# Reordering the setup and the weight preparation of a one-core adaLN transformer block

## The edit

- The positional halves are stored once the early buffers are free, and loaded group by group before SyncE issues the first store of queries and keys; before, they were loaded behind it.
- The ones rows of KS are written by ScalarE (a copy of a broadcast constant) in place of a GpSimd memset, under a semaphore of their own.
- The weight quantiser drops its integer step that isolates the exponent: ScalarE writes the magnitude times 2^22 rounded to bf16 to a buffer of its own, and two VectorE operations finish it in place. Chunk 0 is normalised by GpSimd.
- Bias tables 1 and 2 are issued later by ScalarE, behind the evacuation of queries and keys and of the values.
- Both centring steps of image 1 go from VectorE to ScalarE; its modulation by GpSimd goes into the lead, and its second statistics behind unit 6.
- Weight transposes begin at unit 3 of the lead, two a unit, and the evacuation alternates between two buffers (OT and QF).

```diff
--- before.py
+++ after.py
...
@@ -180,7 +181,7 @@
         ptf = PT[:, :, :, :].rearrange("p a h n -> p (a h n)")
-        w_help = [ptf[:, i * GU:(i + 1) * GU] for i in range(2)]
+        w_lift = [ptf[:, i * GU // 2:(i + 1) * GU // 2].bitcast(BF16) for i in range(3)]
         w_am, w_ns, w_sc, w_in = ([ptf[:, 2 * GU + (3 * i + n) * 2 * FI:2 * GU + (3 * i + n + 1) * 2 * FI]
...
@@ -404,7 +405,7 @@
-        WEIGHTS_AT = {0: (0,), 1: (1,), 2: (2, 3), 3: (4,), 4: (5,), 5: (6,), 6: (7,), 7: (8,)}
+        WEIGHTS_AT = {3: (0, 1), 4: (2, 3), 5: (4, 5), 6: (6, 7), 7: (8,)}
@@ -469,12 +470,27 @@
                 sp.dma_start(dst, pairs).then_inc(done, 16)
-            sp.wait_ge(consts_made, 3)
+            sp.wait_ge(su_ready, 14)
             for g in range(NG):
                 sp.wait_ge(pos_lo, g + 1)
                 sp.dma_start(pos_d[g].rearrange("a s p n -> (s p) a n"), POSHL[g]).then_inc(pos_stored[g], 16)
             mod_rows_next(1)
+            def pos_in(table, lo, side, part):
+                size = DH * HG * S
+                src = bass.AP(tensor=pos_d.tensor, offset=2 * size * part + size * side,
+                              ap=[[HG * S, DH], [4 * size, NG], [1, HG * S]])
+                sp.dma_start(table[lo:lo + DH].rearrange("p (g h) n -> p g (h n)", g=NG), src).then_inc(pos_loaded, 16)
+            sp.wait_ge(ones_made, 1)
+            for g in range(NG):
+                sp.wait_ge(pos_stored[g], 16)
+            for g in range(NG):
+                pairs_in(QS, 64, pos_d, g, 0, 0, 1, pos_loaded)
+                pairs_in(KS, 64, pos_d, g, 1, 0, 0, pos_loaded)
+            pos_in(QS, 96, 0, 0)
+            pos_in(KS, 96, 1, 1)
@@ -489,21 +505,6 @@
             for g in range(2):
                 qk_out(0, g)
-            def pos_in(table, lo, side, part):
...
@@ -662,7 +664,7 @@
                 nc.gpsimd.tensor_tensor(rs[:, :], ve[:, :], half[:, :], ALU.pow).then_inc(ln_rs, 1)
                 if centred:
-                    pool.wait_ge(ln_neg, n - 3)
+                    pool.wait_ge(ln_neg, n - 1)
                     pool.wait_ge(ln_rs, n + 1)
@@ -732,48 +734,48 @@
                 pool.wait_ge(w_stepped, n + 1)
-                nc.gpsimd.tensor_tensor(blocks(w_chunk[n]), blocks(w_help[n % 2]), spread(w_ns[n], 2 * FI), ALU.mult)\
+                nc.gpsimd.tensor_tensor(blocks(w_chunk[n]), blocks(w_chunk[n]), spread(w_ns[n], 2 * FI), ALU.mult)\
                     .then_inc(w_rounded, 1)
+            rstd(0)
             for kc in range(KC):
                 pool.wait_ge(su_evac, 2 * kc + 2)
                 nc.gpsimd.tensor_tensor(WT[:, 1, kc, :], WTF[:, kc, :], WT[:, 0, kc, :], ALU.subtract).then_inc(wt_low, 1)
-            rstd(0)
             for t in range(QT):
                 if t not in POOL0_SKIPS:
                     modulate(0, t)
-            pool.wait_ge(ln_h, QT)
-            pool.wait_ge(su_ready, 14)
-            nc.gpsimd.memset(KS[96:128, :, :].bitcast(F32), TWO_ONES).then_inc(consts_made, 1)
-            pool.wait_ge(consts_made, 3)
+            pool.wait_ge(w_scaled, 1)
+            nc.gpsimd.tensor_tensor(blocks(w_chunk[0]), blocks(w_chunk[0]), spread(w_in[0], 2 * FI), ALU.mult)\
+                .then_inc(w_normed, 1)
             rstd(1)
             for kc in range(KC):
                 first_x_low(kc, kc)
             for g in range(2):
                 qk_low(0, g, FIRST.index(f"p{g}"))
-            scale_weights(0)
-            rstd(2)
+            rstd(2, (ln_xn, QT))
             for g in range(2, NG):
                 qk_low(0, g, FIRST.index(f"p{g}"))
-            scale_weights(1)
-            scale_weights(2)
-            for t in range(QT):
-                modulate(1, t)
-            rstd(3)
+            for n in range(3):
+                scale_weights(n)
             def low_weights(n):
                 pool.wait_ge(w_full, n + 1)
                 kc, n = divmod(n, 3)
                 cols = slice(S * n, min(GU, S * n + S))
-                nc.gpsimd.tensor_tensor(WGU[:, 1, kc, cols], OT[:, 0:cols.stop - cols.start], WGU[:, 0, kc, cols],
+                full = (OT, QF)[(3 * kc + n) % 2]
+                nc.gpsimd.tensor_tensor(WGU[:, 1, kc, cols], full[:, 0:cols.stop - cols.start], WGU[:, 0, kc, cols],
                                         ALU.subtract).then_inc(w_low, 1)
             for u in range(LEAD):
-                for n in WEIGHTS_AT[u]:
+                for n in WEIGHTS_AT.get(u, ()):
                     if n < 6:
                         low_weights(n)
+                    if n < QT:
+                        modulate(1, n)
+                if u == 6:
+                    rstd(3, (ln_xhat, 2 * QT))
                 if u % QT == QT - 1:
@@ -940,9 +942,7 @@
                 act.wait_ge(w_normed, n + 1)
-                if n >= 2:
-                    act.wait_ge(w_rounded, n - 1)
-                nc.scalar.activation(w_help[n % 2], w_chunk[n], ACT.Copy, scale=MAGIC).then_inc(w_lifted, 1)
+                nc.scalar.activation(w_lift[n], w_chunk[n], ACT.Abs, scale=MAGIC).then_inc(w_lifted, 1)
@@ -1001,25 +1001,37 @@
+            def centre_in(src, n, cols, done):
+                act.wait_ge(ln_nm, n + 1)
+                for t in cols:
+                    nc.scalar.activation(Xn[:, t, :], src[:, t, :], ACT.Identity, scale=rs[:, t:t + 1],
+                                         bias=nm[:, t:t + 1]).then_inc(done, 1)
             max_tables(2)
-            bias_tables(1)
             lift_weights(0)
+            act.wait_ge(su_ready, 14)
+            act.wait_ge(consts_made, 2)
+            nc.scalar.activation(KS[96:128, :, :].rearrange("p h n -> p (h n)").bitcast(F32),
+                                 two_ones[96:128, :].broadcast_to([32, H * S // 2]), ACT.Copy).then_inc(ones_made, 1)
             act.wait_ge(wt_low, KC)
             for kc in range(KC):
                 evac_xT(0, kc, kc, first_bank(kc))
             max_tables(3)
-            bias_tables(2)
             for g in range(NG):
                 idx = FIRST.index(f"p{g}")
                 evac_qk(0, g, idx, first_bank(idx))
-                if g == 1:
+                if g == 0:
                     lift_weights(1)
                     lift_weights(2)
+            bias_tables(1)
             for g in (2, 3):
                 act.wait_ge(pos_stored[g], 16)
             for n in range(2):
                 idx = FIRST.index(f"v{n}")
                 evac_v(0, n, idx, first_bank(idx))
+            bias_tables(2)
+            centre_in(X, 0, range(QT), ln_xhat)
             bias_tables(3)
@@ -1030,12 +1042,14 @@
                 b = PS[:, 3 + n % 4, :]
                 if n < 6:
-                    if n:
-                        act.wait_ge(w_low, n)
+                    act.wait_ge(split_lo, NG)
+                    if n > 1:
+                        act.wait_ge(w_low, n - 1)
+                    full = (OT, QF)[n % 2]
                     kc, k = divmod(n, 3)
                     w = min(GU - S * k, S)
                     nc.scalar.activation(WGU[:, 0, kc, S * k:S * k + w], b[:, 0:w], ACT.Copy, scale=WLIFT)
-                    nc.scalar.activation(OT[:, 0:w], b[:, 0:w], ACT.Copy, scale=WLIFT).then_inc(w_full, 1)
+                    nc.scalar.activation(full[:, 0:w], b[:, 0:w], ACT.Copy, scale=WLIFT).then_inc(w_full, 1)
                     return
@@ -1051,6 +1065,7 @@
                 if u % QT == QT - 1:
                     evac_m(0, u // QT, FIRST.index(f"m{u // QT}"))
+            centre_in(Xn, 1, range(QT), ln_xn)
@@ -1068,17 +1083,10 @@
                 nc.scalar.activation(middle(u % QT)[:, j - 1, :], psT[:, 2, :], ACT.Copy).then_inc(st_copied, 1)
-            def centre_in(src, n, cols, done):
-                act.wait_ge(ln_nm, n + 1)
...
@@ -1296,33 +1304,36 @@
                 dve.wait_ge(wq_step, steps_done[0])
-            def block_scales(n):
-                step_done(nc.vector.tensor_reduce(w_am[n], blocks(w_chunk[n]), AX.X, ALU.max, apply_absolute_value=True))
+            def block_scales(n, reduced=False):
+                if not reduced:
+                    step_done(nc.vector.tensor_reduce(w_am[n], blocks(w_chunk[n]), AX.X, ALU.max,
+                                                      apply_absolute_value=True))
                 nc.vector.tensor_scalar(w_ns[n], w_am[n], -1.0 / 6.0, -1e-12, ALU.mult, ALU.min)
                 step_done(nc.vector.tensor_scalar(w_sc[n], w_am[n], TIE / 6.0, 1e-12, ALU.mult, ALU.max))
-                step_done(nc.vector.reciprocal(w_in[n], w_sc[n]))
+                nc.vector.reciprocal(w_in[n], w_sc[n]).then_inc(w_scaled, 1)
+                dve.wait_ge(w_scaled, n + 1)
             def normalise_weights(n):
                 nc.vector.tensor_tensor(blocks(w_chunk[n]), blocks(w_chunk[n]), spread(w_in[n], 2 * FI), ALU.mult)\
                     .then_inc(w_normed, 1)
             def step_weights(n):
-                cc, xr = w_help[n % 2], w_chunk[n]
                 dve.wait_ge(w_lifted, n + 1)
```

(59 more changed lines are left out.)

## The program it belongs to

```python
h = _layernorm(x) * (1 + ca) + sa                    # sa, ca, ga, sb, cb, gb from silu(c) @ wmod
# attention: xn = layernorm(h) * gamma + beta; tok = xn @ w_tok.T; pos = pe @ w_pos.T
attn = (einsum('bqhd,bkhd->bhqk', tok_q, tok_k) + pos_attn[None]) / scale + bias_table[rel]
x = x + ga * (softmax(attn) @ tok_v)
h = _layernorm(x) * (1 + cb) + sb

def fp4_quant_dequant(x):                            # blocks of 16 along the last dim
    scale = maximum(max(abs(xb)) / 6.0, 1e-12)
    idx = searchsorted(_MID, abs(xb / scale))        # grid 0 .5 1 1.5 2 3 4 6
    return _GRID[idx] * sign(xb) * scale

def fp4_linear(x, w):
    return einsum('bsk,nk->bsn', fp4_quant_dequant(x), fp4_quant_dequant(w))
x = x + gb * fp4_linear(silu(fp4_linear(h, w_gate)) * fp4_linear(h, w_up), w_down)
```

## The kernel as it stood

| | |
|---|---|
| time, median of 3 runs | 917.2 us (915.84 to 917.45) |
| profiled execution | 921.33 us, span 919.5 us |
| busy: PE, DVE, ACT, POOL | 814.1, 819.0, 643.6, 642.0 us (89%, 89%, 70%, 70%) |
| mean DMA rate | 84 GB/s; in the first four of 40 slices 304, 276, 272, 200 GB/s |
| chain that ended last | PE 57%, ACT 15%, issue 8%, DVE 6% |

### Profiler output for the unedited kernel

The page is one execution under the profiler, slowest core; times in us unless marked ns, Lnnn a source line. Parts: engine busy times, 40 slices in busy tenths (PEclk is TensorE's granted clock), DMA queues, the critical chain, the costliest instruction groups (busy, mean ns, idle before and its releaser), DMA issues.

```text
span 919.5 us, 15522 instructions
## 1 busy us (share of the span) xinstructions
PE 814.1 (89%) x4084; PEld 356.8 (39%) x4084; DVE 819.0 (89%) x2130; ACT 643.6 (70%) x1256; POOL 642.0 (70%) x685
## 2 busy tenths in 40 slices
PE   3644899989989989989989989988889999999997
PEld 1222333333333333323323333322246666666665
DVE  3799899989999999999988979997789999999984
ACT  3342699899899899899898898885644444454442
POOL 2357587987887887888887887673366666666662
PEclk9976899999999999999999999997989999999999
DMA  9887212122232132132132112220021112221301
GB/s 304 276 272 200 65 36 81 59 87 72 60 95 70 44 113 71 36 116 65 46 108 67 53 56 78 58 87 13 7 75 58 60 57 87 63 67 45 93 28 37
DMA packets 58263, 77.33 MB, mean 84 GB/s; under 512 B 8168, under 2 KB 48752, under 8 KB 58176
## 3 DMA queue, kind: packets, MB, share of 16 engines
q1 hardware_dynamic: 52096, 63.61, 22.8%
q10 hardware_dynamic: 6080, 12.73, 4.0%
HBM read 58.08 MB, written 17.97 MB: 83 GB/s over the span
## 4 chain that ended last, share of the span: by engine, by line
PE 57%; ACT 15%; issue 8%; DVE 6%; DMA 1%; POOL 1%; SPq 1%; ACTq 0%; POOLq 0%; DVEq 0%
PE PS L1890 12%; PE PS L1946 10%; PE PS L1758 8%; PE PS L1812 7%; PE PS L1795 7%; ACT PT L1061 4%; PE PS L1794 4%; PE PS L1693 3%; PE PS L1925 3%; DVE PS L1381 2%; ACT Xn L1075 2%; ACT PM L1061 2%; ACT PT L1069 2%; ACT PM L1069 1%; PE PS L1703 1%
## 5 line engine op out<-in xcount | busy, mean ns | idle before, releaser
L1381 DVE CUSTOM_DVE_ANT_0 PS<-PS,arena 128x512 f32<-128x512 f32 x512 | 343.2, 709 | 9.3 <-PE PS L1758 7.9
L1758 PE MATMUL PS<-KS,QS 112*128 112x512 f16 x512 | 198.2, 394 | 32.0 <-DVE mx L1381 17.9
L1061 ACT ACTIVATE PT<-PT 128x512 f32<-128x512 f32 (+1 forms) x256 | 187.7, 735 | 22.2 <-issue 13.1
L1795 PE MATMUL PS<-QS,KS 114*128 114x512 f16 x512 | 165.1, 386 | 21.3 <-ACT PM L1069 11.6
L709 POOL TENSOR_TENSOR PT<-PT,arena 128x512 f32<-128x512 f32 x120 | 151.7, 1273 | 35.5 <-ACT PT L1069 34.9
L709 POOL TENSOR_TENSOR PM<-PM,arena 128x512 f32<-128x512 f32 x120 | 150.2, 1272 | 15.9 <-ACT PM L1069 15.8
L1407 DVE TENSOR_TENSOR PT<-PS,arena 128x512 f32<-128x512 f32 x192 | 131.7, 688 | 32.8 <-PE PS L1795 32.1
L1812 PE MATMUL PS<-PT,Vc 128*32 128x512 f32 x768 | 138.1, 610 | 7.7 <-ACT PT L1061 4.2
L1890 PE MATMUL PS<-WGU,Vn 128*128 128x512 f16 (+1 forms) x576 | 127.8, 368 | 4.7 <-POOL Vn L829 3.0
L1758 PEld LDWEIGHTS PS<-KS,QS 112*128 112x128 f16 x512 | 49.8, 98 | 178.7 <-DVE mx L1381 76.2
L1946 PE MATMUL PS<-WDN,arena 128*128 128x256 f32 (+1 forms) x384 | 100.7, 393 | 0.6 <-ACT arena L1175 0.6
(11 more groups left out here) (182 smaller groups left out, 1369.3 us busy)
## 6 DMA issues: line engine op xcount, KB each, us to landing
qk_d<-QHL SPq DMA_DIRECT2D x32, 256.0 KB, 2.1
QS<-qk_d SPq DMA_DIRECT2D x64, 128.0 KB, 2.9
KS<-qk_d SPq DMA_DIRECT2D x64, 128.0 KB, 2.8
arena<-rows_h ACTq DMA_DIRECT2D x4, 1792.0 KB, 12.3
X<-x SPq DMA_DIRECT2D x8, 512.0 KB, 4.1
MODL<-mod_d SPq DMA_DIRECT2D x16, 256.0 KB, 3.8
wraw<-x SPq DMA_DIRECT2D x8, 512.0 KB, 3.9
x_d<-wraw SPq DMA_DIRECT2D x8, 512.0 KB, 2.9
```

Source lines behind the costliest of these rows:

```text
L1061: nc.scalar.activation(p, p, ACT.Exp).then_inc(done, 1)
L1381: nc.vector.tensor_tensor_reduce(out=score_bank(N_S * g + t), in0=score_bank(N_S * g + t), in1=G[:, HG * g + t // QT, x0:x0 + S][:, ::-1], ...
L1758: nc.tensor.matmul(score_bank(N_S * g + t), QS[0:ROWS_S, h, P * qt:P * (qt + 1)], KS[0:ROWS_S, h, :], start=True, stop=True).then_inc(s_re ...
L1795: nc.tensor.matmul(bank, KS[0:ROWS_ST, h, P * kt:P * (kt + 1)], QS[0:ROWS_ST, h, :], start=not (j in OUTER and bias_on_pe(u, o)), stop=Tru ...
```

## Timing with the edit

New time over old: 0.9943, so faster.

| | before | after |
|---|---|---|
| time, median | 916.5 us (915.3 to 918.2, 6 runs) | 912.6 us (908.8 to 915.6, 6 runs) |
| ratio | | 0.9943, 95% interval 0.9924 to 0.9962 |
| profiled execution: time, span | 921.33, 919.5 us | 915.60, 913.8 us |

What follows compares the result with a forecast made beforehand. The first maximum at 76.84 us was taken as held back by data (late key loads) and VectorE's quantiser. It gains 8.4 us and the lead cancels: 917.2 - 8.4 = 908.8; predicted 908.7 us, range 904 to 914.5.

Steps and rivals of the forecast that it cites:

- the positional loads fill a gap: SyncE's queue before 56.54 us: positional loads issued there, two big bias tables held back; query and key loads out at about 62.
- The start term: Ahead of the first score: query and key loads land at about 67 us, first maximum at about 68.5, 8.4 us earlier.
- The freeing of VectorE at about 64 us: VectorE's last quantiser step, ending at 76.92 us, loses three integer passes, a centring and one normalisation; done at about 64.
- The lead term: First to last maximum, 24.9 us: about 2 us saved (centring 1.38, perhaps a stall) cancels against ScalarE's centring, some 2 us.
- a time saved ahead of the windows reaches the end one for one: Windows and feed-forward part keep their operations, so time saved before the first score or in the lead should fully reach the end.
- The strongest way to the other side: Late tables and compressed GpSimd and ScalarE weight work hold the second pass at 102 us or later, plus ScalarE's centring: 919 us.

## Afterwards

### Why the direction was right and the size too large

**Main cause.** The kernel is 0.6% faster (ratio 0.9943, interval 0.9924 to 0.9962) because two bounds on the first row maximum, which stood side by side, moved together. Before, the first group's queries and keys let TensorE begin at 74.8 us, and VectorE came free from the weight quantiser at 76.9. After, TensorE begins at 66.3 and VectorE is free at 62.2, and the first maximum comes at 67.0 in place of 76.8 us. About 1.5 of these 9.8 us are the luck of one execution: they stand already at an earlier step of VectorE, the aggregate of image 0's second norm, which starts anywhere from 37.7 to 40.5 us in ten profiled executions. Counted from it the gain is 8.3 us, in both executions of the changed kernel. Either side alone moves the first maximum little: with only the loads reordered and two bias tables issued late it came 0.6 us sooner by that count and the ratio was 0.9994; with only the VectorE, ScalarE and lead part of the change it came 1.7 us later and the ratio was 1.0047, slower. This last run also carries the dearer lead, so its time does not price VectorE's part alone.

**The data side needs both of its halves.** That the positional loads fill a gap if two 1.8 MB bias tables stay off the DMA engines was right. With the tables back in their old places the stage from 44 to 62 us ran at 332 GB/s and 104% share, the first maximum fell to 74.7 us and the kernel took 919.3 us. With the positional loads back behind the first stores, that stage ran at 110 GB/s, the next at 96% share, the first maximum came at 77.3 us and the kernel took 923.3, more than the kernel before. With both put back it was 76.7 us and 922.2, so for loads that stand behind the stores the place of the tables changed next to nothing. Why the first maximum then comes 1.4 to 1.7 us later than in the kernel before, counted from the aggregate, stays open.

**The start term was sized well, by a path that was partly wrong.** The forecast was 8.4 us at the first maximum, and 8.3 were measured from the aggregate (9.8 and 8.8 by the bare times, 67.0 and 68.1 us). The loads of queries and keys were put at 62 us and went out at 60.8. But they were said to land last, at 67, and release the first score; they had landed when TensorE began at 66.3, and the trace names ScalarE's evacuation of the values, which stood behind waits of 5.3 us for a store to land and 1.9 us for GpSimd. The freeing of VectorE at about 64 us was 62.2 and 63.2.

**The lead term failed.** The forecast let the lead cancel: a centring of 1.4 us and a stall saved against 2 us of ScalarE's centring. From the first maximum to the first output evacuation the kernel took 47.4 us before and 51.8 after, so 4.4 us were given back, 1.4 within the lead and 3.0 behind it; 912.6 us was measured where 908.7 was forecast. Two causes were shown. GpSimd's modulation of the next image, packed between the weight passes of the lead, made VectorE wait 2.3 us and TensorE 4.5; with the modulation moved ahead of the lead, and the second statistics two units earlier, the 51.8 us became 48.3. ScalarE's centring (2.07 us) stood between the last row maximum and the first copied score; put into the first two units behind it, 48.3 became 46.1. Both together gave a ratio of 0.9913 (0.9883 to 0.9942), 909.9 us.

TensorE's clock has a part in it that was not separated. In the changed kernel the granted clock is 1.00 of full speed up to 89 us, falls during the 4.5 us in which TensorE waits, and is 0.50, its lower level of 1.2 GHz, from 91.5 to 103 us. With the modulation moved ahead, and that wait gone, it is still 1.00 at 94 us and 0.50 from 96 to 100. From the last maximum to the first output evacuation it is 0.80 on average, for the same 90 matmuls that ran at 0.92 in the kernel before and in the one with both repairs; these stretches take 25.4, 22.4 and 22.2 us.

**That a time saved ahead of the windows reaches the end one for one held roughly.** Of the 5.4 us at the first output evacuation 4.5 were there at the store of the first image's result, and the time fell by 4.0 us by the medians or 5.2 by the ratio.

**The quantiser's share is open.** With the integer step put back, the kernel took 916.3 us (0.9990, interval 0.9970 to 1.0010), 3.8 us more than the changed kernel. Its trace shows none of this on the path: the integer passes cost VectorE 3.9 us, which leaves 1.0 us of the 4.9 us wait for the first score, and from the aggregate of the second norm it is the same 29 us to the first maximum, 80.8 to the first output evacuation and 216.9 to the store of the first image's result. The granted clock over the whole execution was lower (0.968 or less in 8 of 10 executions, against 4 of 18), and at the same 0.972 the two kernels took 911.0 and 913.9 us against 910.3 to 912.7. Whether the step or chance lowered the clock no run shows. Most of VectorE's earlier freedom is not the integer step: of the 37.4 us from that aggregate to its last quantiser step before, 28.1 remained with the old step in the new order, and 24.2 with the new one.

**The strongest way to the other side** was that late tables and packed weight work hold the second pass at 102 us. The second pass began at 94.8 us, against 102.6 before, and what its first matmul waited for last was ScalarE's evacuation of weights (0.9 us), not a table.

### What to carry to other kernels

Where two waits for the same instruction end within a few microseconds of each other, read both and count a gain only from the later of them after the change; each alone may measure as nothing, and a change that moves one may be rejected wrongly. Moving big loads later frees the DMA engines only for work that is put into the freed stretch. When a start moves forward, follow it to the first product of the next stage: work packed into a lead or into its last step takes back what the start gained. And before a shift in one trace is read as the change's, take the times from a step ahead of it.

### What the runs showed of the hardware

The same VectorE operation on 1408 elements takes 1.62 us while GpSimd is idle and up to 3.89 us beside a GpSimd operation. In the kernel before, first alone, then GpSimd and VectorE together:

```profile
52.58 1.62 DVE L1316 SCALAR_TENSOR_TENSOR PT<-PT,wraw 128x1408 f32<-128x1408 f32 x1
...
71.47 3.97 POOL L735 TENSOR_TENSOR wraw<-PT 128x1408 f32<-128x1408 f32 x1
...
73.03 3.89 DVE L1316 SCALAR_TENSOR_TENSOR PT<-PT,WDN 128x1408 f32<-128x1408 f32 x1
```

GpSimd's ends at 75.44, and VectorE's at 76.92, 1.5 us later, about one undisturbed duration: this looks like standing still and then running at full speed, not like being slowed. The Trainium skill's page "SBUF — State Buffer", section "SBUF: two separate sides", states this as an exclusive lock on a shared port pair, held for the whole instruction, between a VectorE operation with two SBUF inputs and a GpSimd operation that reads SBUF; the trace agrees (3.89 us against 1.62).

Tiny GpSimd operations pay the same. In the changed kernel three passes on 128x4 elements between VectorE's quantiser steps:

```profile
57.46 1.60 POOL L660 TENSOR_SCALAR ve<-mv 128x4 f32<-128x4 f32 x1
59.14 1.45 POOL L663 TENSOR_SCALAR neg<-mv 128x4 f32<-128x4 f32 x1
60.56 2.50 POOL L665 TENSOR_TENSOR rs<-ve,half 128x4 f32<-128x4 f32 x1
```

The first took 0.23 us and the last 1.05 us where VectorE left room. Here they end with VectorE's steps or soon behind them: the first at 59.06 us and VectorE's step at 58.97, the second at 60.59 and 60.50.

Two executions of the changed kernel itself differ by 1.1 us at the second norm's aggregate (37.98 and 39.07 us), and the ten profiled executions by 2.8 us, so a shift of this size in one trace of the setup proves nothing.
